# Order of the edge equality work, of the x loads and of the first gathers in a two-layer graph network

### Which function is being tuned?

```python
# layer 0
messages = features[src] * edge_weight[:, None]
aggregated = segment_sum(messages, dst, num_segments=N)
out = act(features * aggregated @ W1 + b1) + act(aggregated @ W2 + b2)   # act: leaky ReLU 0.2
x = layernorm(x + out / norm(out))
# layer 1
nbr = x[dst]                              # edges = stack([src, dst]); dst are the neighbours
messages = ffn(nbr, W1p, b1p, W2p, b2p) * edge_weight[:, None]
agg = segment_sum(messages, src, num_segments=N)
out = ffn(concat([x, agg]), W1u, b1u, W2u, b2u)                          # ffn: two products with gelu
x = layernorm(x + out / norm(out))
```

### Which lines change?

- `order` begins with (0, 0), (0, 1), (0, 2), (1, 0), (0, 3), (1, 1), (0, 4), (1, 2), (0, 5), (1, 3), (1, 4), (1, 5), and from there has (1, k) behind (0, k).
- SP issues the first four loads of x between the pad of the table and the clearing pieces, rather than behind the clearing.
- POOL issues 112 gathers ahead of the scatters rather than 120. The other 280 are spread by `upto` over windows 0 to 93 (three in most, two in some), rather than 3 a window over windows 0 to 90.

```diff
--- before.py
+++ after.py
@@ -50,8 +50,8 @@
     TG = next(g for g in range(G, 0, -1) if TAIL % g == 0 and TAIL // g <= P)
     TP = TAIL // TG
     STEPS = max(NWIN, NCH)
-    EARLY = 30 * WT
-    BEFORE_SCATTER = EARLY // WT - 4
+    EARLY = 28 * WT
+    BEFORE_SCATTER = 3


     SPAN = ((1, 2, 3, 4), tuple(b % JOIN + 1 for b in range(WT)))
@@ -170,13 +170,14 @@


                 assert NWIN >= NCH
-                order = [(1, w) for w in range(BEFORE_SCATTER)]
-                done = BEFORE_SCATTER
-                for k in range(NWIN):
+                order = [(0, 0)]
+                done = 0
+                for k in range(1, NWIN):
                     order.append((0, k))
-                    while done < NWIN and (done - BEFORE_SCATTER) * NWIN <= k * (NWIN - BEFORE_SCATTER):
+                    while done < NWIN and (done <= k - 2 if k < BEFORE_SCATTER + 2 else done * NWIN <= k * (NWIN + 1)):
                         order.append((1, done))
                         done += 1
+                order += [(1, w) for w in range(done, NWIN)]
                 turn = {nk: q for q, nk in enumerate(order)}

                 def block_of(n, k, b):
@@ -214,11 +215,11 @@
                         sp.wait_ge(prepared, 2)
                         pad = zeros[:, 0:PAD // P, :].rearrange("p r f -> p (r f)")
                         sp.dma_start(table[3 * N:3 * N + PAD, :].rearrange("(p r) f -> p (r f)", p=P), pad).then_inc(zeroed3, 16)
+                        for c0 in range(XR):
+                            load_x(c0)
                         for piece in clearing():
                             clear(table_rows[:, 0:D], *piece, zeroed3)
                         sp.dma_start(state[2 * N:2 * N + PAD, :].rearrange("(p r) f -> p (r f)", p=P), pad).then_inc(zeroed, 16)
-                        for c0 in range(XR):
-                            load_x(c0)
                         sp.wait_ge(prepared, 3)
                         for to, of in weight_loads:
                             sp.dma_start(to, of).then_inc(weights_in, 16)
@@ -243,6 +244,9 @@
                                                     in_offset=bass.IndirectOffsetOnAxis(ap=node[0][:, i:i + 1], axis=0),
                                                     ).then_inc(gathered[arrival(i // WT)[0]], 16)

+                        def upto(k):
+                            return min(EARLY + (TILES - EARLY) * k // (NWIN - 4), TILES)
+
                         def scatter(k):
                             pool.wait_ge(taken, k + 1)
                             pool.wait_ge(indexed, k + 1)
@@ -268,7 +272,7 @@
                         pool.wait_ge(zeroed3, 16 * (1 + len(list(clearing()))))
                         for k in range(NWIN):
                             scatter(k)
-                            for i in range(EARLY + 3 * k, min(EARLY + 3 * (k + 1), TILES)):
+                            for i in range(upto(k), upto(k + 1)):
                                 gather(i)
                         pool.wait_ge(scattered, 16 * TILES)
```

### What did one profiled run look like?

The page is one execution under the profiler, slowest core; times in us unless marked ns, Lnnn a source line. Parts: engine busy times, 40 slices in busy tenths (PEclk is TensorE's granted clock), DMA queues, the critical chain, the costliest instruction groups (busy, mean ns, idle before and its releaser), DMA issues. The chain is left out here.

```text
span 3104.4 us, 39223 instructions
## 1 busy us (share of the span) xinstructions
PE 2159.7 (70%) x11956; PEld 1690.1 (54%) x11956; DVE 2217.8 (71%) x5529; ACT 1061.1 (34%) x1964; POOL 2378.8 (77%) x1774
## 2 busy tenths in 40 slices
PE   1026555455555555418999889898899888699997
PEld 0026555444544454416766666666666666466664
DVE  4289877777777777607777777777777777378888
ACT  0000000000000000015554455445445544288887
POOL 7707888888888888755888888888888888578888
PEclk9998555555555555559999999999999999699999
DMA  9959877778777766646777777777777776456664
GB/s 235 239 155 201 169 161 159 162 158 168 162 162 157 149 134 136 121 97 151 173 174 171 171 173 173 172 174 169 162 166 173 173 172 146 97 164 206 208 208 157
DMA packets 1036086, 516.47 MB, mean 166 GB/s; under 512 B 540544, under 2 KB 998336, under 8 KB 1035880
## 3 DMA queue, kind: packets, MB, share of 16 engines
q1 hardware_dynamic: 764616, 372.57, 45.5%
q0 software_dynamic: 144256, 77.17, 18.0%
q10 hardware_dynamic: 127008, 64.23, 7.2%
HBM read 269.97 MB, written 243.84 MB: 166 GB/s over the span
## 5 line engine op out<-in xcount | busy, mean ns | idle before, releaser
L296 PE MATMUL sums<-xg,weigh 128*128 128x64 f32 x1960 | 437.6, 420 | 505.6 <-ACT ms L319 424.2
L540 POOL DMA_INDIRECT state<-ms,sidx x392 | 658.0, 1678 | 169.9 <-issue 118.0
L252 POOL DMA_INDIRECT table<-ms,sidx x392 | 619.4, 1580 | 219.3 <-issue 117.1
L296 PEld LDWEIGHTS sums<-xg,weigh 128*128 128x128 f32 x1960 | 422.4, 329 | 540.9 <-issue 441.1
L364 DVE TENSOR_SCALAR weigh<-rowp,key,ew 128x128 f32<-128x128 f32 (+3 forms) x784 | 426.6, 605 | 251.2 <-PE rowp L284 219.1
L526 POOL DMA_INDIRECT box<-table,node_dst x392 | 391.4, 999 | 128.9 <-issue 113.6
L242 POOL DMA_INDIRECT xg<-in_x,node_src x392 | 386.8, 987 | 120.7 <-issue 109.4
L370 DVE SCALAR_TENSOR_TENSOR seen<-rowp,key,earlier 128x128 f32<-128x128 f32 (+3 forms) x784 | 385.2, 547 | 53.0 <-issue 39.6
L319 ACT ACTIVATE ms<-sums 128x256 f32<-128x256 f32 x98 | 37.6, 383 | 1007.8 <-DMA table<-ms,sidx 972.8
L731 DVE SCALAR_TENSOR_TENSOR leaky<-z_p,bz,leaky 128x512 f32<-128x512 f32 x294 | 219.8, 748 | 179.3 <-ACT leaky L652 107.8
L573 PE MATMUL z_p<-turned_s,wz 128*128 128x512 f32 x588 | 322.8, 632 | 14.1 <-ACT turned_s L646 11.5
(11 more groups left out here) (93 smaller groups left out, 3546.5 us busy)
## 6 DMA issues: line engine op xcount, KB each, us to landing
box<-table SPq DMA_DIRECT2D x97, 768.0 KB
joins<-weigh ACTq DMA_DIRECT2D x98, 640.0 KB
weigh_in<-joins SPq DMA_DIRECT2D x98, 640.0 KB
table<-rows SPq DMA_DIRECT2D x97, 512.0 KB
pair<-state SPq DMA_DIRECT2D x97, 512.0 KB, 3.9
xin<-in_x SPq DMA_DIRECT2D x97, 256.0 KB
state<-y SPq DMA_DIRECT2D x97, 256.0 KB
out<-y SPq DMA_DIRECT2D x97, 256.0 KB, 2.2
```

The source lines that it names most:

```text
L252: pool.indirect_dma_start(out=table[:, :], out_offset=bass.IndirectOffsetOnAxis(ap=sidx[0][:, i:i + 1], axis=0), in_=ms[k % MR][:, b, :], ...
L296: last = pe.matmul(sums[k % 2][:, a * D:(a + 1) * D], block_of(0, k, b)[:, a * P:(a + 1) * P], xg[:, k * WT + b, :], start=b == a, stop=b ...
L540: pool.indirect_dma_start(out=state[:, :], out_offset=bass.IndirectOffsetOnAxis(ap=sidx[1][:, at:at + 1], axis=0), in_=ms[k % SM][:, b, :] ...
```

### How fast was the old version?

| | |
|---|---|
| runs (median) | 3105.22 us (3100.99 to 3105.85) |
| profiled execution | 3106.18 us, span 3104.4 us |
| busy, share of the span | PE 70%, DVE 71%, ACT 34%, POOL 77% |
| DMA | 516.47 MB, mean 166 GB/s |

### What was predicted before the run?

POOL was taken to bound the first stage: the first scatter's time plus a POOL-bound phase of 1113.1 us. Terms -85.5 + 10.5 - 6.3 = -81.3 us gave 3024 us, likeliest range 3015 to 3033, whole range 3008 to 3047.

### What happened to the run time?

Run time went down by 2.3%.

The changed kernel takes 3033.24 us (median of 8 runs, 3028.26 to 3041.37), the kernel before 3105.72 us: a ratio of 0.9772, 95% interval 0.9758 to 0.9786, or 72.5 us less. 3024 us were forecast, with 3015 to 3033 as the likeliest case's own range: the median lies 0.24 us beyond its upper edge. The profiled execution took 3031.12 us (span 3029.3).

What follows compares the result with a forecast made beforehand.

Steps and rivals of the forecast that it cites:

- likeliest case: The forecast of 3024 us for the whole kernel, given 66%, with 3015 to 3033 us as its own range.
- First scatter at 150 us: Start of POOL's scatters: 85.5 us earlier than 235.52, once the clearing's slow last piece ends; bounds 143.7 and 174 us.
- the sum: Clearing's end before the first scatter: bulk at 137.2 us plus a remainder of 12.4, so 149.6, taken as 150.
- Second-stage steps in the scatter phase at nothing: 26 more such steps there, one per window: hidden under POOL's 11.46 us a window, cost 0, bounds 0 and 26 us.
- the slower case: Rival, 3%: in the scatter phase the second-stage step lies on the window's path, 103 us more, 3127 us.
- 112 gathers and the new spacing: Scatter phase: eight gathers move in, +10.5 us; three waits of the last windows go, -6.3 us.
- x loads ahead: Four x loads before the clearing: +4.7 us of clearing time, letting VectorE and ScalarE build rows 0 to 2 early.
- The step that failed: Ahead of the scatters: the first three windows' weights, offsets and evictions, at 4 to 6 us a step, done by about 35 us.
- the 81.84 us of the earlier trace rows: POOL's idle before its first scatter, put down to window 0's weights coming after 26 second-stage windows; the wait goes.
- The waits of the first windows: Start of the scatter phase: 6 us beyond the steady pace kept for a catch-up after VectorE's pause; bounds 0 and 12.
- VectorE's pause for the first store of rows: VectorE stands still at (0,3) until about 169 to 170 us; costs POOL nothing, with 5 us to spare at window 5.
- the one I had priced at 3030 to 3039 us and 11%: Rival, 11%: first row stores land late or first windows wait more, costing 6 to 15 us, 3030 to 3039 us.

Runs made afterwards that it cites:

- order_only: The kernel before with only the new order of the equality work (120 gathers ahead, three a window, x loads behind the clearing); 3033.75 us, ratio 0.9780.
- x_early_only: The kernel before with only the first four x loads moved ahead of the clearing; 3106.07 us, ratio 1.0007.
- x_late: The changed kernel with its first four x loads put back behind the clearing; 3027.63 us, ratio 0.9756, and when repeated 3027.86 us, ratio 0.9759.
- gathers_slow: The changed kernel with a 128x256 scratch fill behind each of the 112 early gathers, which then come every 1.44 us; 3038.29 us in one run.
- after_124: The changed kernel with 124 gathers ahead of the first scatter in place of 112; 3041.66 us, ratio 0.9796.
- gathers_late: The changed kernel with 96 of the 112 early gathers held back until the table is cleared; one run, no total time given, gathers from 144.73 to 264 us.

### Why was the prediction right or wrong?

- First scatter at 150 us: it came at 149.16, by the mechanism worked out: stores of `joins` gone from the stretch, a slow remainder of the clearing, the scatters waiting for it. That it was so near is in part luck: the remainder ended at 146.73 us, 2.9 us before the 149.6 of the sum, and the scatter followed 2.4 us behind, for which the sum had nothing.
- Second-stage steps in the scatter phase at nothing: right; from window 16 on the pace is 11.46 us, and the slower case falls. `order_only` has the same steps with three gathers a window and nearly the same pace, 11.41 us.
- 112 gathers and the new spacing: -6.1 us of waits as worked out; the eight gathers cost 6.5 us and not 10.5. Together that is +0.4 us, where +4.2 were forecast.
- x loads ahead: the 4.7 us of clearing time are of the right size (in `x_early_only` SP's issue of the pad of `state` ends 5.0 us later than in the kernel before, at 174.48 against 169.45 us). What was wrong is that they are of use. They let the matmuls of windows 1 and 2 start in the slow stretch, at 32 and 47 us, and these were evicted at 100 and 179 us; in `x_late`, begun at 148 and 154 us, at 152 and 160 us.
- The step that failed: "their weights, offsets and evictions are a few steps of 4 to 6 us each and are done by about 35 us". The durations came from rows at 266 us, in the scatter phase, and I used them at 30 us beside the stream of gathers. They were not the same there: window 1's eviction started at 100.16 us and window 2's at 179.12. SP was held too: its weight loads took 26.0 us where 15.0 were forecast, and the first store of rows went out at 174.87 us, not at about 165. The trace of before said so. TensorE of the kernel before, and its row for 50:100 us:

```profile
49.52 1.11 PE L284 MATMUL rowp<-ident,key 128*128 128x128 f32 x4 [14.98 <-issue]
65.63 1.12 PE L284 MATMUL rowp<-ident,key 128*128 128x128 f32 x4 [14.99 <-remote]
...
50.00:100.00 50.00, 2.94 (x12) 1.75 (x12) 14.03 (x35) 0.00 (x0) 37.81 (x41) 1.00 1.01 238
```

A window of the second stage took 16 us there, not 3.96, and VectorE worked 14.03 of 50 us. I read the 81.84 us of the earlier trace rows as the price of the order alone. At 3.96 us the 26 windows would have taken 103 us and been done before the gathers ended at 153.68; so in the kernel before, too, the slow stretch is part of what I read as the price of the order. How large a part is open: the stores of `joins` would then have come earlier and held back the clearing, and the kernel before with spaced gathers was not run.

- The waits of the first windows: kept at 6 us, bounds 0 and 12; they came to 18.3, beyond the upper bound, 16.5 of them ahead of window 16. The cause I gave, VectorE's pause for the first store of rows, decided nothing. In `gathers_slow` that pause is seen as thought but a window later, VectorE's next chunk of x coming at 165.95 us (169 to 170 forecast), and POOL hardly waits:

```profile
165.95 0.69 DVE L355 TENSOR_REDUCE means<-xin 128x8 f32<-128x512 f32 x1 [105.55 <-DMA xin<-in_x]
```

- So the time came out at the top of the likeliest case, inside the one I had priced at 3030 to 3039 us and 11%: "more waits" in the first windows, by another mechanism than the row stores. The last scatter ended at 1278.2 us, where about 1267 was forecast; that the profiled time lies nearer, 6.2 us off, is luck in part, with gathers 4.0 us cheaper and later stages 4.7 us shorter in that execution.

### What carries over to other kernels?

A duration belongs to the stretch it was read in: before a step is moved, read what the same engine does at the place it moves to, and ask of every wait put down to "issue" or "remote" whether it repeats. Work that can wait is best kept out of a stretch in which another engine issues indirect DMAs as fast as it can; started there, it can end later than if it had been started afterwards. And of several edits made at once, one may carry all of the gain and another take some of it back: run them apart.

### What did the runs show of the hardware?

Indirect DMAs that POOL issues back to back, one every 1.25 us, slow the other engines. After some 30 us of it a matmul with its weight load mostly takes 2.8 us in place of 0.22, an eviction starts some 64 us after its matmuls have ended and ScalarE is free (36.6 to 100.16 and 114.97 to 179.12 us in the changed kernel), and SP's issues come at multiples of 0.70 us (174.87, 176.97, 179.07 us there). Beyond the stream this lasts 14 us in `order_only`, 39 us in `after_124` and 56 us in `gathers_late` (stream to 264, TensorE slow to 320 us); in `x_late`, whose TensorE had been idle since 33 us, nothing of it is seen 4 us behind the last gather. It shows beside a full and beside a nearly idle DMA (238 GB/s from 50 to 100 us in the kernel before, 26 GB/s in `gathers_late`), at 1.34 us in part, at 1.44 us not at all, and not in the scatter phase, where seven such DMAs take 11.46 us, 1.64 each. TensorE's granted clock was 1.00 from 40 to 180 us in the changed kernel, so it is not the clock.

Which shared thing fills up, if one does, was not found. One candidate is in the Trainium skill, page "NOTIFIC — the notification-queue block", section "7.1 Overflow: three behaviours, one of which stalls the engine": the block that records events can hold engines back when its inner queues fill. No run here shows that it does. If it did, the slow stretch could belong to the recording: every execution listed here has its span and clock on record, so none shows the kernel without it.
